# Attention scores of four heads at once in four row tiles, with Q and K formed by turns in one bank

**Profiler page.** The page is one execution under the profiler, slowest core; times in us unless marked ns, Lnnn a source line. Parts: engine busy times, 40 slices in busy tenths (PEclk is TensorE's granted clock), DMA queues, the critical chain, the costliest instruction groups (busy, mean ns, idle before and its releaser), DMA issues.

```text
span 270.4 us, 4035 instructions; the slowest of 8 cores (267.2 to 270.4 us)
## 1 busy us (share of the span) xinstructions
PE 244.6 (90%) x1465; PEld 187.0 (69%) x1465; DVE 216.7 (80%) x330; ACT 145.2 (54%) x283; POOL 136.7 (51%) x81
## 2 busy tenths in 40 slices
PE   0279999999979999999999999999899999997991
PEld 0268988888867877887878778788656544575780
DVE  0789799999928698898999999999989940799421
ACT  1235471633187468685896758865775720570500
POOL 4142470892917719955880799399279600003000
PEclk9999999999997999999999999999999999999997
DMA  9678834032232320222034020120580440003522
GB/s 160 171 188 240 304 87 136 22 87 78 78 88 79 79 78 4 87 78 81 1 89 156 0 76 22 72 79 0 143 325 3 76 79 2 0 0 52 105 81 82
DMA packets 12120, 24.12 MB, mean 89 GB/s; under 512 B 6176, under 2 KB 6176, under 8 KB 12096
## 3 DMA queue, kind: packets, MB, share of 16 engines
q1 hardware_dynamic: 11456, 21.58, 26.0%
q0 software_dynamic: 640, 2.23, 5.7%
HBM read 22.75 MB, written 1.05 MB: 88 GB/s over the span
## 4 chain that ended last, share of the span: by engine, by line
PE 75%; DVE 12%; ACT 5%; issue 4%; DMA 2%; POOL 0%; DVEq 0%
PE k_ps L1110 18%; PE pt_ps L1146 6%; PE q_ps L1110 6%; PE second_ps L1130 5%; PE second_ps L1250 4%; PE pt_ps L1193 4%; PE second_ps L1193 4%; PE second_ps L1232 4%; PE tr_ps L1157 4%; PE first_ps L1127 3%; DVE ln_bn L780 2%; PE tr_ps L1173 2%; PE q_ps L1193 2%; PE first_ps L1193 2%; PE tr_ps L1193 2%
## 5 line engine op out<-in xcount | busy, mean ns | idle before, releaser
L545 POOL TENSOR_SCALAR look<-masks,lut_diff,lut 128x1024 f32<-128x1024 uint16 x41 | 91.8, 2252 | 24.8 <-DVE masks L870 23.6
L854 DVE COPY_PREDICATED ffn_w<-masks,look 128x1024 int32<-128x1024 uint16 x24 | 42.4, 1765 | 4.8 <-ACT ffn_w L636 4.0
L854 DVE COPY_PREDICATED look<-masks,look 128x1024 int32<-128x1024 uint16 x24 | 39.4, 1641 | 1.3
L654 ACT ACTIVATE probs<-probs,neg_max 128x256 f32<-128x256 f32 x64 | 38.6, 610 | 1.2 <-DVE neg_max L830 1.1
L662 ACT ACTIVATE turned_probs<-pt_ps 128x768 f32<-128x768 f32 x32 | 25.9, 809 | 17.9 <-PE pt_ps L1146 17.4
L1110 PE MATMUL k_ps<-xT_hi,w_hi 128*128 128x512 f32 (+1 forms) x72 | 29.4, 409 | 0.0
L545 POOL TENSOR_SCALAR ffn_w<-masks,lut_diff,lut 128x1024 f32<-128x1024 uint16 x5 | 10.3, 2057 | 34.4 <-DVE masks L870 34.4
L1146 PE MATMUL pt_ps<-ident,probs 128*128 128x128 f32 x192 | 26.3, 273 | 1.5 <-ACT turned_probs L662 1.5
L1110 PE MATMUL k_ps<-xT_hi,w_lo 128*128 128x512 f32 (+1 forms) x72 | 27.3, 380 | 0.0
L1110 PE MATMUL k_ps<-xT_lo,w_hi 128*128 128x512 f32 (+1 forms) x72 | 27.1, 377 | 0.0
L1146 PEld LDWEIGHTS pt_ps<-ident,probs 128*128 128x128 f32 x192 | 22.2, 141 | 5.6 <-issue 3.9
(11 more groups left out here) (208 smaller groups left out, 550.6 us busy)
## 6 DMA issues: line engine op xcount, KB each, us to landing
early<-w_chunks SPq DMA_DIRECT2D x16, 512.0 KB, 3.8
w_raw<-w_chunks SPq DMA_DIRECT2D x12, 512.0 KB, 3.6
ffn_w<-x SPq DMA_DIRECT2D x4, 512.0 KB, 5.8
late<-w_chunks SPq DMA_DIRECT2D x2, 512.0 KB, 6.3
last<-w_chunks SPq DMA_DIRECT2D x2, 512.0 KB, 9.1
late<-x SPq DMA_DIRECT2D x2, 512.0 KB, 9.8
late<-bo POOLq DMA_DIRECT2D x2, 512.0 KB, 6.2
late<-fbias POOLq DMA_DIRECT2D x2, 512.0 KB, 5.2
```

The costliest lines, as they stand in the source:

```text
L545: pool.tensor_scalar(look_buffer(o, j).bitcast(F32), low_bit, lut_diff[:, o, j:j + 1], lut[:, o, 2 * j:2 * j + 1], ALU.mult, ALU.add).then ...
L654: act.activation(row, row, ACT.Exp, scale=-1.0, bias=neg_max[s // 2 % 2][:, t, s % 2:s % 2 + 1], accum_out=sums[g % 2][:, t, h:h + 1]).the ...
L854: counted(dve.copy_predicated(look_buffer(o, dst), masks[:, plane], look_buffer(o, src)))
```

**Timings so far.**

- measured, median of 3 (range): 271.52 us (270.68 to 271.54)
- the profiled execution: own time, span of its slowest core: 272.18 us, 270.4 us
- TensorE (PE) busy: 244.6 us, 90%
- VectorE (DVE) busy: 216.7 us, 80%
- ScalarE (ACT) busy: 145.2 us, 54%
- GpSimd (POOL) busy: 136.7 us, 51%
- spans of the eight cores: 267.2 to 270.4 us

**Task.**

```python
x = x + attention(layernorm(x), Wq, bq, Wk, bk, Wv, bv, Wo, bo)   # 32 heads of 32, causal softmax
x = x + ffn(layernorm(x), qweight, lut4, lut8, bias)
# x is (4, 512, 1024) float32, all W are 1024 x 1024
# ffn: w = lut[row, code] with 4-bit codes (8-bit ones for tokens whose norm is above 64),
#      codes packed bit by bit in int32; y = x @ w.T + bias
```

**Change tried.** The score products of the four heads of a group are made in one go, the wide ones in one slot and the narrow ones in the next, each head in its own row tile and its own PSUM bank. The fourth bank is that of Q: Q and K are now both formed in K's bank, and each projection waits for ScalarE's copy of the one before. The maxima of a group follow the same order, four wide and then four narrow. `probs` gets a fifth buffer. ScalarE makes the exponentials one head ahead instead of two, and its other work stands in a new order around them. Of the late leaves three in eight move from GpSimd to ScalarE. The pieces of the output product are spread over the last slots anew.

```diff
-STEPS_FIRST = 4 * STEPS
+STEPS_FIRST = 4 * STEPS - STEPS_SLOT // 2
+ROWS = 5
...
     if (o, j) >= (DQ_FIRST - 1, LEAVES // 2):
-        return BY_POOL
+        return BY_SCALAR if j in (0, 3, 6) else BY_POOL
...
+        SCORE_BANKS = (0, 1, 6, 4)
...
-            return [(g, m) for g in range(2, GROUPS) for m in (Q, K)
-                    if slot_of_step((2 * g + m + 1) * STEPS - 1) + (2 if m == Q else 1) == s]
+            return [divmod(n, 2) for n in range(3, 2 * GROUPS) if 2 * n - 6 == s]
...
-            return q_ps[:, 0:QN] if m == Q else k_ps[:, :]
+            return k_ps[:, 0:QN] if m == Q else k_ps[:, :]
...
@@ ScalarE, the slot loop @@
                 if s < HEADS:
                     keep_turned(s)
-                    if s % GH == GH - 1:
-                        widen_inverse(s // GH)
+                for use in fills_of_slot.get(s, []):
+                    if use[1] == "weights":
+                        weights_turned(*use)
                 if s % GH == 1 and s > GH:
                     keep_group(s // GH - 1)
-                if s + 2 < HEADS:
-                    exponential(s + 2, 0)
-                    exponential(s + 2, 1)
+                if s + 1 < HEADS:
+                    exponential(s + 1, 1)
+                    exponential(s + 1, 0)
+                if s % GH == GH - 1 and s < HEADS:
+                    widen_inverse(s // GH)
                 for o, j in scalar_leaves(s):
                     leaf(o, j)
...
@@ VectorE @@
-            def maximum(s):
+            def maximum(g, t):
...
+                if g >= 2:
+
+                    dve.wait_ge(exp_done[t], (g - 1) * GH)
+                dve.wait_ge(scores_done[t], (g + 1) * GH)
+                cols = slice(0, QN) if t == 0 else slice(QN, QN + SEQ)
+                for h in range(GH):
+                    s = g * GH + h
+                    if s >= ROWS:
+                        dve.wait_ge(probs_turned, s - ROWS + 1)
+                    src = banks[SCORE_BANKS[h]]
+                    dve.tensor_tensor_reduce(probs[:, s % ROWS, cols], src[:, 0:QN] if t == 0 else src,
...
-                if s % 2 == 0 and s + 2 < HEADS:
-                    maximum(s + 2)
-                    maximum(s + 3)
-                if s % GH == GH - 2 and s < HEADS:
+                if s % GH >= 2 and s + GH < HEADS:
+                    maximum(s // GH + 1, (1, 0)[s % GH - 2])
+                if s % GH == GH - 1 and s < HEADS:
                     inverse(s // GH)
...
@@ TensorE @@
-                        if g == 1:
-
-                            pe.wait_ge(v_copied, m + 1)
-                        elif g > 1:
-
-                            pe.wait_ge(qk_kept, qk_count(g - 1, m))
+                        if n > 2:
+
+                            pe.wait_ge(qk_kept, n)
+                        elif n == 2:
+
+                            pe.wait_ge(v_copied, 1)
...
-            def scores(pair):
-
-                g, h = divmod(2 * pair, GH)
+            def scores(g, t):
+
                 pe.wait_ge(qk_kept, qk_count(g, K))
-                if pair == 0:
+                if g == 0 and t == 1:
                     pe.wait_ge(v_copied, 5)
+                elif t == 1:
+
+                    pe.wait_ge(max_done[0], g * GH)
                 else:
 
-                    pe.wait_ge(max_done, 4 * pair)
-
-                def product(e, t):
-                    rows_of = slice((h + e) * HD, (h + e + 1) * HD)
+                    pe.wait_ge(max_done[1], (g + 1) * GH)
+                for h in range(GH):
+                    rows_of = slice(h * HD, (h + 1) * HD)
                     qs, ks = qk[rows_of, g % 2, t * P:(t + 1) * P], qk[rows_of, g % 2, QN:QN + SEQ]
+                    bank = banks[SCORE_BANKS[h]]
                     if t == 0:
-                        return pe.matmul(first_ps[:, e * QN:(e + 1) * QN], qs,
-                                         ks.rearrange("r (t c) -> r t c", c=P)[:, 0:TILES:2, :],
-                                         start=True, stop=True)
-                    return pe.matmul(banks[e], qs, ks, start=True, stop=True)
-
-                product(0, 0).then_inc(strip_done, 1)
-                product(1, 1).then_inc(scores_done[1], 1)
-                product(0, 1).then_inc(scores_done[1], 1)
-                pe.wait_ge(strip_done, pair + 1)
-                product(1, 0).then_inc(scores_done[0], 1)
+                        bank = bank[:, 0:QN]
+                        ks = ks.rearrange("r (t c) -> r t c", c=P)[:, 0:TILES:2, :]
+                    pe.matmul(bank, qs, ks, start=True, stop=True).then_inc(scores_done[t], 1)
...
-                if s % 2 == 0 and s + 2 < HEADS:
-                    scores(s // 2 + 1)
                 middle = min(until, steps + STEPS_SLOT // 2)
                 project(steps, middle)
+                if s % GH >= 2 and s + GH < HEADS:
+                    scores(s // GH + 1, (1, 0)[s % GH - 2])
...
+                for number, kind, index in fills_of_slot.get(s, []):
+                    if kind == "weights":
+                        turn_weights(number, index)
                 project(middle, until)
```

More of the change, by code:

```diff
@@ L244, in build @@
         probs_base = (nc.sbuf_base + 31) // 32 * 32
-        probs = sb("probs", [P, TURNED, 6 * P])
+        probs = sb("probs", [P, ROWS, 6 * P])
         turned_probs = sb("turned_probs", [P, TURNED, 6 * P])
@@ L252, in build @@
         w_lo += [xT_pairs[1], xT_pairs[3], w_parts[:, 1], w_stack[:, 1]]
-        neg_max = [sb(f"neg_max{i}", [P, OWN, 2]) for i in range(2)]
+        neg_max = [sb(f"neg_max{i}", [P, OWN, GH]) for i in range(2)]
         sums = [sb(f"sums{i}", [P, OWN, GH]) for i in range(2)]
@@ L312, in build @@
                  q_ps[:, :], k_ps[:, :], first_ps[:, :], tr_ps[:, :]]
-        OUT_BANKS = (4, 5, 0, 1)
+        SCORE_BANKS = (0, 1, 6, 4)
+        OUT_BANKS = (5, 4, 0, 1)
         TURN_BANKS = (2, 3, 6, 7)
         X_BANKS = [0, 2, 6, 0]
-        EVACUATE = [4, 5, 0, 1, 6, 2, 3, 7]
+        EVACUATE = [5, 4, 0, 1, 6, 2, 3, 7]
         consts = sem("consts")
@@ L343, in build @@
         scores_done = [sem("scores_done_first"), sem("scores_done_second")]
-        strip_done = sem("strip_done")
-        max_done = sem("max_done")
+        max_done = [sem("max_done_first"), sem("max_done_second")]
         exp_done = [sem("exp_done_first"), sem("exp_done_second")]
@@ L595, in split_hi @@
                 elif n == F_CHUNK + RING + 2:
-                    act.wait_ge(scores_done[1], HEADS)
+                    for t in range(OWN):
+                        act.wait_ge(scores_done[t], HEADS)
                 elif n == F_CHUNK + RING + 1:
@@ L627, in keep_projected @@
                     for t in range(OWN):
-                        act.wait_ge(scores_done[t], (g - 1) * GH // 2 * (1 + t))
-                src = q_ps[:, 0:QN] if m == Q else k_ps[:, :]
-                act.activation(projected(g, m), src, ACT.Identity, bias=bias[:, m, g:g + 1],
+                        act.wait_ge(scores_done[t], (g - 1) * GH)
+                act.activation(projected(g, m), proj_bank(m), ACT.Identity, bias=bias[:, m, g:g + 1],
                                scale=SCALE if m == K else 1.0).then_inc(qk_kept, 1)
@@ L648, in exponential @@
                 g, h = divmod(s, GH)
-                act.wait_ge(max_done, 2 * s + t + 1)
+                act.wait_ge(max_done[t], s + 1)
                 if g >= 2 and h == 0:
                     act.wait_ge(inv_done, g - 1)
-                row = probs[:, s % TURNED, 0:QN] if t == 0 else probs[:, s % TURNED, QN:QN + SEQ]
-                act.activation(row, row, ACT.Exp, scale=-1.0, bias=neg_max[s // 2 % 2][:, t, s % 2:s % 2 + 1],
+                row = probs[:, s % ROWS, 0:QN] if t == 0 else probs[:, s % ROWS, QN:QN + SEQ]
+                act.activation(row, row, ACT.Exp, scale=-1.0, bias=neg_max[g % 2][:, t, h:h + 1],
                                accum_out=sums[g % 2][:, t, h:h + 1]).then_inc(exp_done[t], 1)
@@ L710, in _ @@
             split_hi(QK_CHUNK + 5)
[L711 to L714, removed]
+            exponential(0, 1)
+            exponential(0, 0)
             for s in range(SLOTS):
@@ L732, in _ @@
                 n = chunk_of_slot(s)
[L733 to L738, removed]
+                if n is not None:
                     split_hi(n)
@@ L814, in x_lo @@
                                   ALU.subtract).then_inc(x_lo_done, 1)
-            def maximum(s):
-                if s == 0:
+            def maximum(g, t):
+                if g == 0:
                     dve.wait_ge(consts, 5)
                     dve.wait_ge(blocks_loaded, OWN * 16)
[L821 to L830, removed]
+                if g >= 2:
[8 more added lines that the diff above has]
+                    dve.tensor_tensor_reduce(probs[:, s % ROWS, cols], src[:, 0:QN] if t == 0 else src,
                                              hidden[:, :, :].rearrange("p t c -> p (t c)")[:, cols], -1.0, UNSEEN,
```

(32 more changed lines are left out.)

**Outcome.** Slower: a run takes 3.3% more time than it did.

The changed kernel takes 280.45 us (280.22 to 281.31, 4 runs) beside 271.53 us of the kernel before on the same chip: a ratio of 1.0332, 95% interval 1.0288 to 1.0376. The profiled execution took 280.56 us, with spans from 274.8 to 278.7 us.

The account below looks back on a forecast made before the run. TensorE was taken as full, with VectorE right behind: about 9 us saved on TensorE, capped by VectorE's 6.2 us of free time. 271.5 - 6.2 + 1 (bank waits) = 266.3 us, range 261 to 272.5.

Parts of the forecast that it names:

- What TensorE saves: Scores of each head group: four row tiles take 1.8 to 1.9 us instead of 2.98; eight groups save about 9 us.
- the price of the waits at ScalarE: Projections waiting for ScalarE's copy of the one before, in the shared bank: 1 us taken back from the gain.
- the leaves "fit": 16 leaves moved to ScalarE at 1.06 us: 17 us more on 78 busy of 106, holding up some short handovers.
- VectorE's free time: From 100 to 206 us VectorE's work stays the same and its 6.2 us of free time cap the gain.
- The one bank: Each projection waits for ScalarE's copy of the one before; transposes lie between and hide most of it.
- The strongest way to the other side: TensorE waits some 1.5 us per group behind VectorE's four wide maxima; with ScalarE's leaves 275 us; slower overall had 0.18.
- The second half of that way: ScalarE's extra leaves add as much as the maxima waits, some 1.5 us in each of eight groups.

**Why the prediction was wrong.**

The forecast was 266.3 us, a gain of 5 us; measured were 280.45 us, a loss of 9 us. The main cause: TensorE now waits for ScalarE, which works through its instructions in order. From 60 to 230 us TensorE stands 8.6 us for exponentials, which are made one head ahead instead of two, and 4.5 us for ScalarE's copies out of the one bank that Q and K now share. The kernel before with only the exponentials put one head ahead went from 271.4 to 281.75 us; that alone is the size of the whole loss, and more than the 9.4 us that the four row tiles give. It shows what the short look-ahead can cost. How much of the changed kernel's own loss is due to it is not isolated, as the repairs below show.

- What TensorE saves was estimated at 1.8 to 1.9 us per group of four heads instead of 2.98, about 9 us in all. Right in the group read: from the first wide product to the next transposes 1.15 us, for the narrow ones 0.65 us, together 1.80 us, and 9.4 us for eight groups. The Trainium skill, "TensorEngine Tiling (Array Packing)", section "Key Properties", says that different tiles can load weights and multiply in parallel; the trace agrees, with the four wide products starting within 0.01 us.
- The step that failed is the price of the waits at ScalarE: 1 us was taken back for the shared bank, the leaves "fit", and the exponentials one head ahead were given no price at all. Measured were 4.5 us of waits for the bank and 8.6 us for exponentials. ScalarE was judged by its busy sum (78 of 106 us and 17 us more), not by what must be done between two moments. TensorE turns the exponentials of head s (transposes), ScalarE copies that out (0.8 us), then makes the next head's exponentials (1.3 us), and only then can TensorE turn head s + 1. One such round, TensorE's rows and then ScalarE's (start, us, engine, line, operation):

```profile
197.25 0.82 PE L1137 MATMUL pt_ps<-ident,probs 128*128 128x128 f32 x6
200.16 0.88 PE L1137 MATMUL pt_ps<-ident,probs 128*128 128x128 f32 x6 [2.09 <-ACT probs L654]
```

```profile
198.10 0.81 ACT L662 ACTIVATE turned_probs<-pt_ps 128x768 f32<-128x768 f32 x1 [0.27 <-PE pt_ps L1137]
198.81 0.71 ACT L654 ACTIVATE probs<-probs,neg_max 128x512 f32<-128x512 f32 x1
199.52 0.50 ACT L654 ACTIVATE probs<-probs,neg_max 128x256 f32<-128x256 f32 x1
```

- With handovers the round takes 2.91 us, and TensorE had nothing else to do in it. In the kernel before the next head's exponentials were already there, and TensorE needed 2.07 us from the first head of a group to the second. Over heads 4 to 24 the row tiles should have saved 5 x 1.18 = 5.9 us, and the stretch grew by 4.7 (83.68 to 88.42 us): 10.6 us were taken back. TensorE was idle for 8.2 of them, 5.1 for exponentials and 2.9 for the bank; the other 2.4 us are busy time that did not fall as far as the score products did (83.68 to 80.22 us).
- VectorE's free time, 6.2 us, was forecast to cap the gain. The changed kernel doesn't come near that cap: VectorE is busy some 17.7 of 20 us. With the leaves back on GpSimd and the exponentials made further ahead, VectorE was busy 59.12 of 60 us while TensorE was idle for 5.3 us, and the time was still 1.4% above the kernel before. So the bound was of the right kind, but it was reached without a gain.
- The same run says what the main cause does not show. TensorE's waits for exponentials were gone, and yet heads 4 to 24 took 84.89 us, beside 85.10 us with the leaves put back alone, and heads 24 to 31 25.11 us beside 25.12. TensorE waited for VectorE and for ScalarE's copies instead.
- The end of the loop was not looked at. Seven heads there went from 21.74 to 26.78 us on the slowest core. Only 0.95 us of that is more idle time of TensorE. Another 1.65 us are the clock, which fell on this core alone. The rest, 2.4 us, is work: eight output matmuls (some 3.4 us) that the change moved ahead of head 31, less what the new score products save there. The part behind head 31 had eight matmuls fewer and shrank by only 0.4 us: TensorE stands 2.19 us there for the second layer norm, for which it did not wait before. So next to nothing of the moved work came back.
- The leaves (the lookups' first step) were held harmless. In the changed kernel they cost 3.3 us between heads 4 and 24 on TensorE's timeline (88.42 us with them, 85.10 without), and 280.45 us became 278.8 when they went back to GpSimd. A leaf takes ScalarE 1.24 us and not the 1.06 us of the forecast, which were those of another operation: 16 of them are 20 us, not 17. Moved alone, in the kernel before, they cost 8.3 us, much of it by two places where one stood ahead of a copy that TensorE needed and by the clock behind them.
- The one bank was held to be mostly hidden. In the changed kernel it is 4.5 us of waits. It also takes the slack that a repair needs: with the leaves on ScalarE and exponentials two heads ahead, TensorE's waits for exponentials vanished and those for the projection's copy rose to 11.4 us, in all 282.8 us.
- The strongest way to the other side was named with 275 us, but for the wrong wait: TensorE waiting for the maxima in runs of four cost 0.4 us. It grew when ScalarE's waits shrank: it was 2.6 us with the leaves back on GpSimd, and 3.4 us with the exponentials further ahead as well. The second half of that way, ScalarE's leaves, was part of the loss.
- What a stop of TensorE can cost beyond itself was left out: its clock. On core 1 of the changed kernel the wait of 2.09 us for an exponential is followed by this (columns: stretch, length, busy TensorE, weight loads, VectorE, ScalarE, GpSimd, granted clock, DMA share, GB/s):

```profile
196.00:199.00 3.00, 2.07 (x36) 1.46 (x28) 1.38 (x3) 1.61 (x4) 0.00 (x0) 1.00 0.34 45
199.00:202.00 3.00, 1.84 (x8) 1.27 (x9) 2.17 (x3) 2.03 (x6) 2.02 (x1) 0.83 1.01 333
202.00:205.00 3.00, 3.00 (x11) 0.67 (x9) 0.00 (x0) 1.47 (x5) 1.45 (x2) 0.60 1.00 287
205.00:208.00 3.00, 2.99 (x18) 1.29 (x10) 2.28 (x7) 1.69 (x4) 0.00 (x0) 1.00 0.90 365
```

0.17 x 3 + 0.40 x 3 = 1.7 us of full-speed time are gone in six microseconds, between the levels of 2.4 and 1.2 GHz. All eight cores had this wait, and only core 1 lost its full clock before head 31 (core 7 was granted 0.94 from there to the end, core 1 0.98). The four output matmuls behind it, on core 1 and on core 7:

```profile
200.87 3.50 PE L1245 MATMUL k_ps<-early,attT 128*128 128x512 f32 x4
202.68 1.88 PE L1245 MATMUL k_ps<-early,attT 128*128 128x512 f32 x4
```

Not settled: how the changed kernel's loss divides exactly among exponentials, leaves and bank. The parts don't add up (10.3, 8.3 and some 17 us alone, in the old order, and 9 us net together), since one wait hides another and each order has its own short places. The four row tiles and the new spread of the output matmuls were not run by themselves; what they give and cost is read from timelines alone.

**What to carry to other kernels.**

When an engine is full and its work is thinned out, don't ask whether the others' busy sums fit; follow one handover round (here transposes, copy, exponentials, transposes) and compare it with the shortest distance between its two ends, above all where a loop runs out of filling work. In the kernel before, giving up one head of look-ahead cost 10.3 us and giving up the second bank 16.9 us, more than the 9.4 us of busy time saved here. And look at the engine beside the full one: VectorE, busy 80.22 of 83.68 us, left little to gain, and once ScalarE's waits were cured it held TensorE up.

**What the runs showed of the hardware.**

- Short stops of TensorE can cost twice, on some cores and not on others. With Q and K in one bank in the kernel before, no wait for the copy left TensorE's matmuls idle for more than 1.6 us, and yet the granted clock of the slowest core was 0.91 in each stretch of 20 us from 80 to 200 us. Another core, same program and execution, kept 1.00 from 100 us on and ended at 280.8 instead of 289.7 us. The Trainium skill, "TensorE: Matmul & The Clock Gate", section "A second HAM failure mode: psum-queue depth-cycling", tells of a clock that goes back and forth between its two levels when TensorE is idle briefly but often between groups of matmuls. The trace agrees on the slowest core (granted 1.00, 0.73, 0.85 and 1.00 in the four stretches of 4 us from 116 to 132 us), and not on the other, which had waits of the same kind at full clock. So one program that stops TensorE often can take different times on its cores, and the slowest counts. In the changed kernel all eight cores had the same wait of 2.1 us for an exponential; behind it the clock fell on one of them, which cost it 1.65 us from head 24 to 31, and on the other seven it kept its full level in these heads.
- VectorE's predicated copies into the FFN weights got quicker beside a less busy GpSimd: over heads 4 to 24, 1816 ns in the kernel before with GpSimd busy 59.67 of 83.68 us, 1637 ns in the changed kernel with 31.23 of 88.42, and 1896 ns in the changed kernel with the leaves back on GpSimd (66.20 of 85.10). The Trainium skill, "SBUF — State Buffer", section "Who interferes with whom", says that a VectorE instruction with two inputs from SBUF contends with a GpSimd one that reads SBUF; the trace agrees. This was a real gain of the moved leaves, in a place where it didn't count while TensorE waited for ScalarE.
